# The last sums of slot 1 and the spread of the reciprocal sums on GpSimd

**Profiler page.** How to read it: one execution, slowest core, us unless ns; L and a number is a source line. 1 busy time by engine, 2 the same in 40 slices (tenths; PEclk the granted TensorE clock), 3 DMA queues, 4 the chain that set the end, 5 groups by cost and what they waited for, 6 DMA issues and landing times.

```text
span 486.2 us, 8376 instructions; the slowest of 8 cores (479.0 to 486.2 us)
## 1 busy us (share of the span) xinstructions
PE 444.4 (91%) x2978; PEld 360.6 (74%) x2978; DVE 359.0 (74%) x841; ACT 304.4 (63%) x625; POOL 114.5 (24%) x105
## 2 busy tenths in 40 slices
PE   7889999979999999999987799999899899999980
PEld 6666766757889778989876467667688776989870
DVE  5798888784777646597866988987659655667866
ACT  3459999893844237447564799997584334545552
POOL 1003000022745251021235500000359441001211
PEclk9799999999999999999998999999999999999996
DMA  7589767987700200007487295920610000000002
GB/s 188 190 213 283 185 176 197 250 237 230 260 2 1 66 0 1 1 3 193 131 191 202 86 253 156 250 80 1 188 52 1 0 1 0 1 1 1 1 0 86
DMA packets 29800, 52.98 MB, mean 109 GB/s; under 512 B 2032, under 2 KB 12400, under 8 KB 29680
## 3 DMA queue, kind: packets, MB, share of 16 engines
q1 hardware_dynamic: 29760, 52.45, 39.5%
HBM read 41.96 MB, written 14.68 MB: 117 GB/s over the span
## 4 chain that ended last, share of the span: by engine, by line
PE 67%; DVE 12%; ACT 7%; issue 7%; POOL 4%; DMA 2%; SPq 0%; POOLq 0%; DVEq 0%; ACTq 0%
PE bank L786 13%; PE bank L763 9%; PE bank L937 7%; PE bank L970 6%; PE bank L742 5%; PE bank L926 4%; PE bank L686 4%; ACT probs L1193 3%; PE bank L727 3%; PE bank L745 3%; PE bank L712 2%; PE bank L844 2%; PE bank L858 2%; PE bank L808 2%; DVE masked L1551 2%
## 5 line engine op out<-in xcount | busy, mean ns | idle before, releaser
L1193 ACT ACTIVATE probs<-masked,nmax 128x512 f32<-128x512 f32 x128 | 91.6, 718 | 20.6 <-DVE nmax L1551 20.6
L1551 DVE CUSTOM_DVE_ANT_0 masked<-bank,mask 128x512 f32<-128x512 f32 x128 | 86.3, 686 | 22.4 <-PE bank L926 11.5
L937 PE MATMUL bank<-ident,probs 128*128 128x128 f32 x512 | 77.8, 275 | 10.3 <-ACT probs L1193 7.4
L937 PEld LDWEIGHTS bank<-ident,probs 128*128 128x128 f32 x512 | 59.7, 140 | 29.3 <-issue 14.0
L1430 DVE TENSOR_TENSOR hid_lo<-hid_z_cat,hid_hi 128x512 fp32r<-128x512 f32 x48 | 42.8, 897 | 38.4 <-ACT hid_z_cat L1100 31.0
L926 PE MATMUL bank<-stk 128*128 128x512 f32 x128 | 60.2, 473 | 4.4 <-issue 2.8
L1185 ACT ACTIVATE pT<-bank 128x512 f32<-128x512 f32 x80 | 46.9, 586 | 5.9 <-PE bank L937 5.1
L1092 ACT ACTIVATE hid_hi<-hid_z_cat,vectors 128x512 fp32r<-128x512 f32 x32 | 23.2, 724 | 32.3 <-PE bank L786 31.6
L763 PE MATMUL bank<-stk,v_hi 128*128 128x512 f32 x128 | 41.4, 404 | 0.0
L786 PE MATMUL bank<-v_hi,hid_hi 128*128 128x256 f32 x128 | 36.5, 285 | 1.4 <-DVE hid_lo L1430 1.4
L970 PE MATMUL bank<-pT,vn 128*32 128x256 f32 x512 | 33.8, 385 | 3.7 <-DVE ag L1593 3.7
(11 more groups left out here) (175 smaller groups left out, 1074.0 us busy)
## 6 DMA issues: line engine op xcount, KB each, us to landing
stk<-qk_parts SPq DMA_DIRECT2D x56, 256.0 KB, 6.7
qk_parts<-adjT_raw SPq DMA_DIRECT2D x8, 512.0 KB, 4.8
adjT_raw<-in_adj_turned SPq DMA_DIRECT2D x4, 1024.0 KB, 10.2
v_lo<-whole_V SPq DMA_DIRECT2D x4, 1024.0 KB, 12.0
qk_parts<-pT SPq DMA_DIRECT2D x6, 512.0 KB, 6.8
probs<-in_adj SPq DMA_DIRECT2D x2, 1024.0 KB, 14.1
pT<-in_adj SPq DMA_DIRECT2D x2, 1024.0 KB, 15.1
res<-in_x SPq DMA_DIRECT2D x4, 512.0 KB, 11.7
```

Of the source, the lines that this page charges most:

```text
L937: last = pe.transpose(bank[:, k * P:(k + 1) * P], PR[:, t % PROBS, k * P:(k + 1) * P], ident[:, :])
L1193: act.activation(PR[:, i % PROBS, :], SM[:, i % MASKED, :], ACT.Exp, scale=-1.0, bias=NMAX[:, i % MASKED:i % MASKED + 1], accum_out=RS[:, ...
L1551: dve.tensor_tensor_reduce(SM[:, i % MASKED, :], banks[4 + i % SCORE_BANKS][:, :], MASK[s][:, b, :], -float(HD) ** -0.5, 3.0e38, ALU.add, ...
```

**Old kernel.**

- median of 3 runs: 488.77 us (488.54 to 488.96)
- profiled execution, its own time: 487.98 us
- its span in the trace: 486.2 us on the slowest core (479.0 to 486.2 us over the cores)
- TensorE matmul busy: 444.4 us, 91%
- VectorE busy: 359.0 us, 74%
- ScalarE busy: 304.4 us, 63%
- GpSimd busy: 114.5 us, 24%
- a copy to `pT` on VectorE, mean: 685 ns
- the power in the inverse deviations of a norm, GpSimd, mean: 1163 ns
- second pair's attention in the trace: first score 256.9 us, last transposed spread 345.6 us

**Reference program.**

```python
# layer 0: masked attention, 8 heads of 32
scores = where(adj > 0, q @ k.T / sqrt(32), -9e15)
x = layernorm(x + softmax(scores) @ v @ Wo + bo)
# layer 1: sum over neighbours and two products with relu
x = layernorm(x + relu(((1 + eps) * x + adj @ x) @ W1 + b1) @ W2 + b2)
# layer 2: the same with rmsnorm and silu, 1024 hidden
h = silu(rmsnorm((epsilon * x + adj @ x) @ V1 + c1) * rms)
x = layernorm(x + h @ V2 + b2)
# layer 3: normalised Laplacian and softplus
pre = xn @ W_self + (L @ xn) @ W_neigh
x = layernorm(x + softplus(pre))
```

**Patch.** The relu, the residual and the log sum of slot 1 in the first pair become three GpSimd operations per part (VectorE does relu and residual in one). The reciprocal stays on VectorE with a second buffer, and the spread goes to GpSimd; the last spread of a pair stands behind the inverse deviations of the first norm there. The last pair keeps its sums on VectorE. The waits are set anew to match.

```diff
--- before.py
+++ after.py
@@ -208,7 +208,7 @@
         RBS = sb("rbs", [P, N])
         NMAX = sb("nmax", [P, MASKED])
         RS = sb("rs", [P, 2, SET_TILES])
-        RR = sb("rr", [P, SET_TILES])
+        RR = sb("rr", [P, 2, SET_TILES])
 
         STATS = two("stats", [P, NB, 6])
         MV = two("mv", [P, NB, 2])
@@ -397,7 +397,7 @@
         dve_v = signal("dve_v", v1, ahead=v0)
         dve_max = signal("dve_max", tiles)
         dve_pT = signal("dve_pT", [i for i in tiles if i % SET_TILES in BY_VECTOR])
-        dve_recip = signal("dve_recip", [(p, n) for p in range(SETS) for n in range(2)])
+        dve_recip = signal("dve_recip", range(SETS))
         dve_attn = signal("dve_attn", range(SETS))
         dve_add = signal("dve_add", acc_blocks)
         dve_stat = signal("dve_stat", stat_blocks)
@@ -412,14 +412,19 @@
         dve_hid = signal("dve_hid", hids)
         dve_yl = signal("dve_yl", blocks)
         dve_pre = signal("dve_pre", blocks)
-        dve_soft = signal("dve_soft", soft_parts)
+        dve_soft = signal("dve_soft", [(0, 0)])
         dve_log = signal("dve_log", [(s, part) for s, part in soft_parts if s])
+        last_soft = signal("last_soft", range(2))
 
 
         pool_res = signal("pool_res", [(1, 1), (1, 0), (2, 0), (2, 1)], ahead=[(0, s) for s in SLOTS])
         pool_var = signal("pool_var", norms)
         pool_rstd = signal("pool_rstd", norms)
         pool_sum = signal("pool_sum", [0])
+        pool_spread = signal("pool_spread", range(SETS))
+        pool_relu = signal("pool_relu", range(2))
+        pool_soft = signal("pool_soft", range(2))
+        pool_log = signal("pool_log", range(2))
         pool_out = signal("pool_out", blocks)
         pool_deg = signal("pool_deg", [(s, n) for s in SLOTS for n in range(6)])
 
@@ -943,7 +948,7 @@
                             bank = work_bank(("rb", p))
                             pe.wait_ge(*bank_read(it, ("rb", p)))
 
-                            pe.wait_ge(*dve_recip.at(it, (p, 1)))
+                            pe.wait_ge(*pool_spread.at(it, p))
                             for b in range(2):
                                 cols = slice((p % 2 * 2 + b) * P, (p % 2 * 2 + b + 1) * P)
                                 last = pe.transpose(bank[:, cols], REXP[:, cols], ident[:, :])
@@ -1182,6 +1187,8 @@
 
                             if t < SET_TILES and j >= 2:
                                 act.wait_ge(*spilled[j - 2].at(it, (1, 0), 1))
+                            if it > 1 and SET_TILES <= t < 2 * SET_TILES and j == 1:
+                                act.wait_ge(*pool_log.at(it, 1, 1))
                             act.activation(PT[:, t // SET_TILES % 2, j, :, b % 2 * P:(b % 2 + 1) * P],
                                            work_bank(("pT", t))[:, :].rearrange("p (k q) -> p k q", q=P),
                                            ACT.Copy).then_inc(*act_pT.step(t))
@@ -1347,7 +1354,7 @@
                         if L < 3:
                             dve.wait_ge(*dve_add.at(it, (L, s, b // 2 if L == 0 else b)))
                         elif s:
-                            dve.wait_ge(*dve_log.at(it, (1, b // 2)))
+                            dve.wait_ge(*(pool_log.at(it, b // 2) if it < PAIRS else dve_log.at(1, (1, b // 2))))
                         elif b == 0:
                             dve.wait_ge(*(pool_sum.at(it, 0) if it < PAIRS else (last_sum, 1)))
                         dve.bn_stats(STATS[s][:, b, :], src[:, b, :]).then_inc(*dve_stat.step((L, s, b)))
@@ -1450,13 +1457,14 @@
                     rows = SOFT_ROWS[s][part]
                     dve.wait_ge(*act_soft.at(it, (s, part, 0)))
                     dve.scalar_tensor_tensor(out=PA[s][:, rows, :], in0=PA[s][:, rows, :], scalar=0.0, in1=XN[s][:, rows, :],
-                                             op0=ALU.max, op1=ALU.add).then_inc(*dve_soft.step((s, part)))
+                                             op0=ALU.max, op1=ALU.add
+                                             ).then_inc(*(last_soft.step(part) if s else dve_soft.step((s, part))))
 
                 def add_log(it, s, part):
 
                     rows = SOFT_ROWS[s][part]
                     dve.wait_ge(*act_soft.at(it, (s, part, 2)))
-                    dve.wait_ge(*dve_soft.at(it, (s, part)))
+                    dve.wait_ge(*(last_soft.at(1, part) if s else dve_soft.at(it, (s, part))))
                     total = dve.tensor_tensor(PA[s][:, rows, :], PA[s][:, rows, :], TMP[s][:, rows, :], ALU.add)
                     if s:
                         total.then_inc(*dve_log.step((s, part)))
@@ -1497,10 +1505,6 @@
 
                 def finish_before(it, i):
 
-                    if i in (2, 3):
-                        residual(it, 1, i - 2)
-                    if i in (4, 5):
-                        add_log(it, 1, i - 4)
                     if i in (6, 7):
                         statistics(it, 4, 1, range(2 * (i - 6), 2 * (i - 6) + 2))
 
@@ -1568,20 +1572,17 @@
 
                             if t < SET_TILES and j >= 2:
                                 dve.wait_ge(*spilled[j - 2].at(it, (1, 0), 1))
+                            if it > 1 and SET_TILES <= t < 2 * SET_TILES and j == 1:
+                                dve.wait_ge(*pool_log.at(it, 1, 1))
                             dve.tensor_copy(PT[:, t // SET_TILES % 2, j, :, b % 2 * P:(b % 2 + 1) * P],
                                             work_bank(("pT", t))[:, :].rearrange("p (k q) -> p k q", q=P)
                                             ).then_inc(*dve_pT.step(t))
                         if (p := set_at(i, 9)) is not None:
 
                             dve.wait_ge(*act_exp.at(it, SET_TILES * p + SET_TILES - 1))
-                            dve.reciprocal(RR[:, :], RS[:, p % 2, :]).then_inc(*dve_recip.step((p, 0)))
-                            dve.wait_ge(*dve_recip.at(it, (p, 0)))
-
                             if p >= 2:
-                                dve.wait_ge(*pe_rb.at(it, p - 2))
-                            dve.tensor_copy(REXP[:, p % 2 * D:(p % 2 + 1) * D].rearrange("p (t d) -> p t d", d=HD),
-                                            RR[:, :].unsqueeze(2).to_broadcast([P, SET_TILES, HD])
-                                            ).then_inc(*dve_recip.step((p, 1)))
+                                dve.wait_ge(*pool_spread.at(it, p - 2))
+                            dve.reciprocal(RR[:, p % 2, :], RS[:, p % 2, :]).then_inc(*dve_recip.step(p))
                         if (p := attn_at(i)) is not None:
                             s, g, _, _ = tile_of(SET_TILES * p)
                             cols = slice(p % 2 * D, (p % 2 + 1) * D)
@@ -1749,6 +1750,29 @@
                     pool.wait_ge(*pool_deg.at(it, (s, 4)))
                     pool.tensor_scalar(NSO[s][:, :], DRS[s][:, 0, :], -1.0, None, ALU.mult).then_inc(*pool_deg.step((s, 5)))
 
+                def finish_rows(it, part):
+
+                    rows = SOFT_ROWS[1][part]
+                    pool.wait_ge(*act_soft.at(it, (1, part, 0)))
+                    pool.tensor_scalar(PA[1][:, rows, :], PA[1][:, rows, :], 0.0, None, ALU.max).then_inc(*pool_relu.step(part))
+                    pool.wait_ge(*pool_relu.at(it, part))
+                    pool.tensor_tensor(PA[1][:, rows, :], PA[1][:, rows, :], XN[1][:, rows, :], ALU.add
+                                       ).then_inc(*pool_soft.step(part))
+                    pool.wait_ge(*pool_soft.at(it, part))
+                    pool.wait_ge(*act_soft.at(it, (1, part, 2)))
+                    pool.tensor_tensor(PA[1][:, rows, :], PA[1][:, rows, :], TMP[1][:, rows, :], ALU.add
+                                       ).then_inc(*pool_log.step(part))
+
+                def spread(it, p):
+
+                    pool.wait_ge(*dve_recip.at(it, p))
+
+                    if p >= 2:
+                        pool.wait_ge(*pe_rb.at(it, p - 2))
+                    pool.tensor_copy(REXP[:, p % 2 * D:(p % 2 + 1) * D].rearrange("p (t d) -> p t d", d=HD),
+                                     RR[:, p % 2, :].unsqueeze(2).to_broadcast([P, SET_TILES, HD])
+                                     ).then_inc(*pool_spread.step(p))
+
                 def add_log(it, s):
 
                     pool.wait_ge(*act_soft.at(it, (s, 0, 2)))
@@ -1800,9 +1824,12 @@
                                        ).then_inc(*pool_down[L].step("w" if L == 1 else part))
 
                 for it in range(1, PAIRS + 1):
+                    for p in range(0 if it == 1 else 1, SETS - 1):
+                        spread(it, p)
                     if it == 1:
                         split_lo(w_up[1][1][:, :, :], w_up[1][1][:, :, :].bitcast(F32), w_up[1][0][:, :, :], w1_hi, w1_lo)
                     rstd(it, 0, 0)
+                    spread(it, SETS - 1)
                     pool.wait_ge(*dve_xl.at(it, (0, 0)))
                     down_lo(it, 1)
                     rstd(it, 0, 1)
@@ -1836,8 +1863,11 @@
                         add_log(it, 0)
```

(3 more changed lines are left out.)

**Estimate beforehand.** In attention three engines carry almost equal loads and no one engine sets the pace; TensorE has 67% of the chain of waits. Sum: 488.8 - 2.0 (sums) - 1.5 (spreads) + 0.3 (GpSimd's lateness) = 485.6 us, range 483.6 to 488.3.

**After the run.** Change in run time: +0.5%.

The changed kernel takes 490.69 us (median of 5 runs, 489.97 to 491.88), the kernel before 488.72 us beside it. The ratio is 1.005, 95% interval 1.003 to 1.007: half a per cent slower, where 485.6 us was forecast. In the experiments some executions ran longer with a lower granted clock on some cores; medians are over all executions of a kernel, the ratios leave those out.

What follows compares the result with a forecast made beforehand.

Steps and rivals of the forecast that it cites:

- five tiles of slack: GpSimd's spreads in attention: one of some 0.6 us has five tiles before TensorE transposes it.
- the term of 0.3 us: Cost allowed for GpSimd's sums (0 to 0.5 us alone) and its spreads in attention together: 0.3 us.
- the 4.7 us of spreads: Attention: 16 spreads of 0.296 us leave VectorE; a third, 1.5 us, was counted as gain.
- about 9.5 us of work per set of eight tiles: VectorE's load per set in attention: masking, three PSUM copies, reciprocal, spread and product, about 9.5 us.
- the 2.7 us of sums: Second pair's attention, first tiles: two residuals and two log sums leave VectorE; about 2 us of gain expected.
- GpSimd takes 1.32 us for a sum of 128x512: GpSimd's rate for the moved sums; two parts of relu and two sums were to take 8 to 10 us.
- The last spread of a pair: GpSimd, behind the inverse deviations: late by 1.5 us, should still just fit.
- The strongest way to the other side: GpSimd's relus take 2.4 us, statistics hold VectorE 3 us, last spreads hold TensorE: 490 us; slower by over 0.2%: 0.07.

**Why the prediction was wrong.**

The main cause of the slower time: the first of the sixteen spreads (a spread copies the reciprocal row sums of eight tiles over the columns of their heads, for TensorE to transpose) stood in GpSimd's program behind two sums of x and a bias, and x lands only at 39.6 to 45.2 us, by core. TensorE, for which VectorE had made that spread by about 40 us in the kernel before, waited for it 1.4 to 3.7 us on every core, once. With that one spread moved ahead of the two sums and nothing else changed, the kernel took 485.76 us where the kernel before took 488.37 (ratio 0.9957, 0.9938 to 0.9976); with the wait put into the kernel before and nothing moved to GpSimd, it took 491.18 us (ratio 1.0071). The changed kernel's ratio was 1.005. By the ratios with and without the wait, from two series, it costs some 0.9% (1.005 less 0.9957, which is 4.5 us of 488.4), and the rest of the change gains some 0.4%. Put in alone it cost 0.7% (0.5 to 1.0).

**A spread has five tiles of slack, and late spreads and late sums together cost 0.3 us.** This is the step that failed: the term of 0.3 us came to some 4.5 us. The prediction set the spread's duration against the slack from reciprocal to transpose, and that holds for fifteen of them: TensorE waited for no other spread. It did not ask what GpSimd's program holds ahead of the first. The trace of before showed it: ahead of its bias sums GpSimd stood still 37.6 us, released by the DMA of x, and worked at them from 43.89 to 48.63 us on the slowest core. It was 24% busy, but this idle time was a wait in its own program order, and no room for work placed behind it. In the kernel after, the spread, ready to go at 40.5 us on the slowest core, began at 49.09, right behind the second bias sum. The Trainium skill, "PSUM — Partial Sum Buffer", section Engine vs sequencer instructions, says that the queues of ScalarE, VectorE and GpSimd are strictly first in, first out; this trace agrees.

**How a wait of 3.7 us becomes 4.4 us.** On the core with the longest wait the first transposed spread came 23.8 us after the first score in place of 20.1, and the next one 10.0 us later in place of 8.6: masking stood idle for scores 4.5 us and then 1.3 us more, exp 4.0 us for masked scores, and the stream had to fill again. With 0.6 us won at the end of the attention, this core's first attention took 90.6 us in place of 86.2.

**Of the 4.7 us of spreads taken from VectorE a third, 1.5 us, reaches the end.** The size was about right. Without the first wait the first pair's attention took 85.4 us in place of 86.2, and with the spreads alone on GpSimd the second pair's took 87.1 in place of 87.8, so 1.5 us together. The place was not: from spread to spread most sets take what they took (8.6, 11.0, 8.6, 8.6 us), and the gain stands in the last sets, where 8.9 us became 8.6 and 7.3 became 7.0. In the steady sets VectorE did not set the pace. The prediction gave VectorE about 9.5 us of work per set of eight tiles, more than the 8.6 us in which a set passes. It added up mean durations, but in the profile an instruction starts before the one ahead of it has ended: in the kernel before, two maskings start at 51.59 and 52.20 us, 0.61 us apart, where a masking was counted as 0.77 us. In the set from 49.61 to 58.24 us on the slowest core there, VectorE was busy 7.75 us, ScalarE 8.54 and TensorE 8.30. So the share of a third was a guess that came out by luck.

**Of the 2.7 us of sums taken from VectorE 2 us reach the end, and GpSimd's share is done in time.** This step failed too, though it did not make the loss. GpSimd's duration was forecast well, 8 to 10 us, and came to 8.4 from the first relu to the last sum (two relus of 1.5 us and four sums of 1.28). The gain was not there: with only these sums on GpSimd the kernel took 488.74 us, ratio 1.0006 (0.9989 to 1.0023). In the kernel before, the statistics of the second part began 12.0 to 13.5 us after the pair's first score, by core. In the changed kernel VectorE came to them 10.1 us after it on one core, waited 2.26 us there for the last log sum, and began at 12.3. So on seven of the eight cores; TensorE then waited 1.7 to 2.2 us for a copy that VectorE makes behind the statistics, 0.5 us before the change. On the one core whose sums were done in time, the first transposed spread of the second pair came 21.0 us after the first score, on the seven others 21.6 to 22.4 (22.0 to 23.5 before the change). The deadline was read off the old schedule, which the change itself brought forward. No run took that wait away, so how much of the 2 us it took is not shown.

**GpSimd takes 1.32 us for a sum of 128x512.** It was 1.28 to 1.30, against 0.69 on VectorE for the log sum, 1.9 times as long. The Trainium skill, "GPSIMD Engine Reference", section 3.1 Elementwise, has a float32 sum of 2048 elements per partition 1.96 times slower than on VectorE; the trace agrees for 512.

**The last spread of a pair is late by 1.5 us and just fits.** It was (reciprocal at 113.75 us, spread at 115.24 on one core of the kernel after), and it fitted: no core shows TensorE waiting for it, and the last two transposed spreads are 7.0 us apart in place of 7.3.

**The strongest way to the other side** was put at 490 us with a relu of 2.4 us each and late last spreads. The time was about that, the mechanism was not: the relu took 1.5 us, and the spread that was late was the first.

What stays open: the corrected order gains 0.43% (2.1 us of 488.4; 1.2 to 3.0), and the two attentions in the trace show 0.8 and 0.9 us of it. The remaining 0.4 us lies within that interval and was not traced. No run had the spreads alone in the corrected order, so the share of the spreads in that gain rests on the traces, and not on a measured time.

**What to carry to other kernels.**

Before work is moved to an idle engine, look at what ends its idle time: an engine that waits in order for a transfer is not free for anything placed behind that wait, however low its busy share. Check the first instance and the last of a repeated operation by themselves; the average instance says nothing about them. And when the donor engine gets faster, its own later waits come sooner, so set the receiver's finish against the new schedule.

**What the runs showed of the hardware.**

VectorE and GpSimd held each other up where VectorE's mask of 128x2048 met GpSimd's scaling of rows (part of the last norm). On one core of the kernel after the mask began at 273.60 us, while a scaling ran to 273.93, and took 1.41 us, to 275.01; the next scaling of 128x256 began at 273.91 and took 2.18 us. On the other seven cores the scaling beside the mask took 2.18 to 2.20 us and the mask 1.26 to 1.42. The two groups of the first core with their shortest, median and longest duration in ns:

```profile
L1786 POOL TENSOR_SCALAR xn<-ag,mv,rstd x8: 1217/1221/2182, 271.5 to 282.6; 128x256 f32<-128x256 f32 x8
```

```profile
L1320 DVE TENSOR_SCALAR mask<-pT x2: 1219/1313/1407, 38.4 to 273.6; 128x2048 bf16<-128x2048 f32 x2
```

In the kernel before the mask took 1.22 us each time, and it met the power of GpSimd's inverse deviations instead, which took 1.95 or 1.96 us there on every core, where its median is 1.04. The scaling lay beside the mask for 1.10 us (273.91 to 275.01) and lost 0.96 us, as if it had stood still for most of that. The Trainium skill, "SBUF — State Buffer", section SBUF: two separate sides, describes the pair of ports that the two engines share as an exclusive lock, held for a whole instruction. The trace agrees in size: the mask lost 0.19 us behind a scaling already running, the scaling 0.96 us behind the mask. No run here was made to isolate it, and it had no part in the loss, since GpSimd met the mask in the corrected order too, and that kernel was faster than the one before.
